# Six-layer Perceiver kernel: an expert layer that takes a tile's output products ahead of its hidden products, with the weights split during the sigmoid layer

## The chip, the core and the metric

The kernel runs on one core of one Trainium2 chip. The metric is the device time of one execution in microseconds (us), the median over several runs. Smaller is better.

## What is computed

A residual stream x of 128 x 32 = 4096 tokens of width 256 passes six layers, each applied to a layer normalisation of x and added back: cross attention with a softmax, a state space layer, a feed-forward layer with quantized numbers, cross attention with a sigmoid, self-attention, and a layer of eight experts. The change touches the last three:

```python
# L1_xattn: 128 batches, 32 queries against 257 context rows, 16 heads of 16
scores = jax.nn.sigmoid(jnp.einsum('blhd,bshd->bhls', q, k))
o = jnp.einsum('bhls,bshd->blhd', scores, v).reshape(B, L, E);  return o @ Wo.T
# L1_attn: the 32 tokens of a batch against each other
attn = jnp.einsum('bhid,bhjd->bhij', q, k) * scale + phi_bias(L)[None, None]
out = jnp.einsum('bhij,bhjd->bhid', jax.nn.softmax(attn, axis=-1), v)
# L1_ffn: each token goes to the one expert of its largest route probability
routes = jnp.argmax(route_prob, axis=-1)
for e in range(8):
    h = jax.nn.gelu(t @ w1[e] + b1[e]);  y = h @ w2[e] + b2[e]
    out = jnp.where((routes == e)[:, None], y, out)
out = out * route_prob_max[:, None]
```

## The kernel before

All of x lies in on-chip memory (`xres`) as 32 tiles of 128 tokens x 256. Each layer is a block in which five engines run hand-ordered programs of their own: PE (matrix products and transposes), ACT, DVE, POOL and SP, which only starts transfers. Each program is a loop over tiles or batches that calls small functions in a fixed order; semaphores say when a result is there. Products are made of fp16 pairs: a value v is split into hi = fp16(v), on ACT, and lo = fp16(v - hi), on DVE or POOL, and a product is the sum of hi x hi, hi x lo and lo x hi. Weights are scaled by WS = 64 first.

**Expert weights.** The eight experts have two matrices each, 16 pieces of 128 x 2048 numbers. Split, they fill W, [128, 16, 2, 2048] in fp16. The first AHEAD = 8 pieces are split in the self-attention, the others in sort_tokens.

**Sigmoid layer** (sigmoid_attention, L934). A turn takes one of 128 batches; a group is four of them. PE makes queries (x_psM), keys (x_psK, L1105), values (x_psV), scores (x_psS, L1199) and their product with the values (attend, x_psO, L1219). DVE takes, by turn, lo_k (L1385), lo_v (L1391), lo_pT (L1377, 128 x 1024), and once or twice per group lo_q and qx (L1358, L1361), the extract of the heads' own columns (L1398), lo_ob, the residual and the layer normalisation. POOL spreads the queries over a block diagonal (L1066), two operations per group, hi and lo, and splits the context (L1058). The next key product on PE waits for lo_k to have emptied x_psK.

**Self-attention** (self_attention, L2131). 32 tiles. Per tile PE makes queries, keys, values, scores, transposes of the probabilities and the attend (L2290, out a_psO, 48 products), which needs lo_pT (L2550) from DVE. DVE also does the maximum (L2533, L2538), lo_q or lo_v, count (L2578, the statistics of the rows), and at the end of each tile lo_w (L2572): a quarter piece, 128 x 512, of the expert weights. ACT does hi_w (L2461) at the end of its tile, and SP loads a whole piece (1 MB, L2223) every fourth tile. Every second tile DVE normalises two tiles (L182). POOL spreads the queries here too (L2235). The buffers of this layer lie in the half of W that is not yet in use.

**sort_tokens** (L2663). The router: for each of 32 tiles a normalisation (DVE for even tiles, POOL for odd), two transposes on PE (L2728), a copy on ACT (L2772), and two products into x_psL (L2734). PE transposes one tile ahead, over two buffers. Of the eight late pieces 0 to 3 are split in this loop, hi_w on ACT (L2760) at tiles 5, 13, 21, 29 and lo_w on DVE (L2811) at the tile behind each; pieces 4 to 7 after it, scaled (L2764) and rounded (L2767) on ACT, and subtracted on POOL (L2799). Then DVE works through a chain of small operations (L2834 to L2896) that ends in two tables: for each of 39 slots the owner (an expert) and for each row of a slot the token.

**expert_tiles** (L2899). 39 slots of 128 tokens. POOL gathers the rows (L3066), subtracts the low part of the hidden numbers (lo_hid, L3060) and scatters the result (L3074). DVE: normalise (L3099), lo_xn (L3105), add_bias (L3115, four operations per half), finish (L3123, L3126, L3130). ACT: hi_xn (L3003), take_bias (L3010), take_low (L3016), gelu (L3024), hi_hid (L3032). PE: transpose T (L2950, two products into psX), hidden H (L2966 and L2967, 32 products into psH, two halves), outputs O (L2978 and L2979, 16 products into psY). The order on PE is

```python
for c in range(U):                     # one slot s each
    transpose(s + 1); e[s + 1] = expert(pe, s + 1)   # reads the owner's number
    hidden(s, e[s])                                  # first products
    outputs(s - 1, e.pop(s - 1))                     # second products
```

and on DVE lo_xn(s+1), add_bias(s, 0), add_bias(s, 1), normalise(s+2), finish(s-1). T(s+1) waits for normalise(s+1), which in this order stands behind add_bias(s-1, 1); add_bias waits for take_low on ACT, and that for the products of H(s-1).

Of the kernel before, what the change touches and what calls it, by code (L numbers as in the profile page):

```python
# [933 lines left out]
def sigmoid_attention(nc, d, xres, con, norm):  # L934
# [4 lines left out]
    with ExitStack() as ctx:  # L939
# [73 lines left out]

        @block.sync
        def _(sync):
# [238 lines left out]
        def _(act):  # L1254
# [86 lines left out]
            hi_ob(LASTI, 1)  # L1341

        @block.vector
        def _(dve):
# [36 lines left out]
            def lo_k(i, c):  # L1381
# [749 lines left out]
def self_attention(nc, d, xres, con, norm, ahead):  # L2131
# [10 lines left out]
    with ExitStack() as ctx:  # L2142
# [10 lines left out]
        late = ahead.W[:, AHEAD:].rearrange("p n h f -> p (n h f)")  # L2153
        free = [0]

        def lent(dims, turns, axes):

            size, pairs = math.prod(dims.values()), []
            for _ in range(turns):
                pairs.append(tuple(late[:, free[0] + n * size:free[0] + (n + 1) * size].rearrange(axes, **dims) for n in range(2)))  # L2160
                free[0] += 2 * size
            return pairs
# [24 lines left out]
        w_in, w_hi, w_lo = sem("w_in"), sem("w_hi"), sem("w_lo")  # L2187
        stage = sb("stage", [P, PIECE], F32)
# [216 lines left out]
        def _(act):  # L2405
# [72 lines left out]
            def body(i):  # L2478
                for c in range(2 * U):
# [16 lines left out]
                    hi_w(i, c)  # L2496
# [3 lines left out]
        def _(dve):  # L2500
# [94 lines left out]
            def body(i):  # L2595
                for c in range(2 * U):
# [19 lines left out]
                    lo_w(i, c)  # L2616
# [7 lines left out]

class Ahead:
# [642 lines left out]
```

## Times and profile before

| | us |
|---|---|
| median of 3 runs | 2903.12 (2901.89 to 2906.99) |
| the profiled execution, its own time | 2901.02 |
| span of its profile | 2899.2 |
| PE busy | 2486.8 (86%) |
| DVE busy | 2180.6 (75%) |
| ACT busy | 1935.3 (67%) |
| POOL busy | 1614.3 (56%) |
| mean granted PE clock | 0.928 of full speed |

Shares are over the whole span; the stages differ. On the trace's clock the sigmoid layer's turns run from 1488 to 2106, the self-attention's from 2150 to 2490, sort_tokens from 2495 to 2590 and expert_tiles from 2591 to the end. In the rows the first number is the start in us, the second how long it took, and in brackets stands how long the engine was idle before it and what released it. Names are out<-in.

### The profile page before, as it was taken

Reading aid. Unit: us, or ns where it says so; the run is one execution under the profiler, and the core shown is the slowest. Engines: PE = TensorE matmul, PEld = TensorE weight load, DVE = VectorE, ACT = ScalarE, POOL = GpSimd, SP = SyncE. Lnnn points to the kernel's source line nnn. Section 1 sums busy time; section 2 is a strip of 40 time slices with the busy share of each in tenths; the row PEclk is TensorE's granted clock in tenths of the full one; section 3 lists DMA queues with packets and bytes.
Section 4 is the critical chain, followed back from the end, with each engine's and each line's share of the span. In section 5 each row is a group of like instructions: output and inputs, shape, how many; then the busy total and the mean of one; then the engine's idle time right before and its main releaser. Section 6 shows DMA issues by size and latency. Waiting matters only on the chain. (4 is left out here: it accounts for less than half of the span.)

```text
span 2899.2 us, 97754 instructions
## 1 busy us (share of the span) xinstructions
PE 2486.8 (86%) x38790; PEld 1920.0 (66%) x38790; DVE 2180.6 (75%) x4939; ACT 1935.3 (67%) x4320; POOL 1614.3 (56%) x1709
## 2 busy tenths in 40 slices
PE   3999999999928999976969999999947777639997
PEld 2777777777715777753548888888736666526665
DVE  4899999999947999974367777777658888456665
ACT  2788888888838999943447777777735555335554
POOL 3776777777534555520056766666436566435554
PEclk9999999999958999997989999999969889559999
DMA  5222222222100000000022221222011111221110
GB/s 155 64 75 70 70 71 83 70 70 71 31 15 1 1 1 1 1 15 17 1 86 68 68 63 57 68 68 68 19 36 35 37 43 44 84 65 36 38 38 29
DMA packets 123292, 140.20 MB, mean 48 GB/s; under 512 B 17184, under 2 KB 115264, under 8 KB 120672
## 3 DMA queue, kind: packets, MB, share of 16 engines
q1 hardware_dynamic: 114992, 123.60, 14.2%
q0 software_dynamic: 3744, 10.31, 1.2%
q8 instruction: 316, 5.18, 0.8%
q14 instruction: 128, 1.05, 0.1%
q10 hardware_dynamic: 4112, 0.07, 0.1%
HBM read 123.78 MB, written 10.16 MB: 46 GB/s over the span
## 5 line engine op out<-in xcount | busy, mean ns | idle before, releaser
L2081 DVE TENSOR_TENSOR_SCAN m_s<-m_a,m_psBx 128x2048 f32<-128x2048 f32 x64 | 282.7, 4417 | 21.6 <-PE m_psBx L1856 18.8
L1377 DVE SCALAR_TENSOR_TENSOR x_pTl<-x_psS,x_pTh 128x1024 f16<-128x1024 f32 x128 | 156.7, 1224 | 174.1 <-ACT x_pTh L1285 174.1
L676 ACT ACTIVATE x_prob<-x_prob,x_low 128x257 f32<-128x257 f32 x512 | 254.4, 513 | 5.2 <-DVE x_low L802 3.5
L1867 PE MATMUL m_psS<-m_s,all_ident 128*128 128x256 f32 x1024 | 237.3, 385 | 0.9 <-DVE m_s L2081 0.9
L1867 PEld LDWEIGHTS m_psS<-m_s,all_ident 128*128 128x128 f32 x1024 | 190.2, 191 | 42.8 <-issue 18.2
L802 DVE CUSTOM_DVE_ANT_0 x_prob<-x_psS,x_masked,x_prob 128x256 f32<-128x256 f32 x512 | 216.1, 477 | 1.6 <-PE x_psS L558 1.4
L1988 ACT ACTIVATE m_a<-m_dt,m_rate 128x248 f32<-128x248 f32 x512 | 205.8, 489 | 5.0 <-DVE m_s L2081 4.6
L691 ACT ACTIVATE x_kh<-x_psK,x_bk 128x256 f16<-128x256 f32 x256 | 107.3, 470 | 131.7 <-PE x_psK L442 131.7
L817 DVE SCALAR_TENSOR_TENSOR x_pTl<-x_psT,x_pTh 128x512 f16<-128x512 f32 x256 | 163.4, 679 | 0.5 <-ACT x_pTh L684 0.5
L2966 PE MATMUL e1t_psH<-e1t_xnp,ea_w 128*128 128x256 f16 x624 | 159.8, 284 | 2.3 <-issue 0.5
L1066 POOL TENSOR_TENSOR x_qbdh<-x_qh,all_mask4h 128x1024 f16<-128x1024 f16 x32 | 60.6, 1893 | 181.6 <-DVE x_ql L1358 181.6
L2290 PE MATMUL a_psO<-ea_w 128*64 128x128 f16 x1536 | 98.5, 264 | 71.8 <-DVE ea_w L2550 71.8
L2235 POOL TENSOR_TENSOR ea_w<-ea_w,all_mask4h 128x1024 f16<-128x1024 f16 x64 | 121.3, 1899 | 61.5 <-DVE ea_w L2511 61.5
L1058 POOL TENSOR_TENSOR x_ctxl<-x_ctx,x_ctxh 128x512 f16<-128x512 f32 x128 | 149.4, 1167 | 10.6
L1298 ACT ACTIVATE x_vh<-x_psV 128x512 f16<-128x512 f32 x128 | 76.4, 597 | 116.8 <-PE x_psV L1105 116.8
L347 POOL TENSOR_TENSOR x_ctxl<-x_ctx,x_ctxh 128x512 f16<-128x512 f32 x128 | 148.4, 1159 | 10.7
L442 PE MATMUL x_psK<-x_ctxh,x_wkh 128*128 128x256 f16 x512 | 141.2, 276 | 6.2 <-POOL x_ctxl L347 5.0
L2290 PEld LDWEIGHTS a_psO<-ea_w 128*64 128x64 f16 x1536 | 92.6, 138 | 80.8 <-DVE ea_w L2550 80.8
L1279 ACT ACTIVATE x_psS<-x_psS 128x1024 f32<-128x1024 f32 x128 | 129.0, 1008 | 24.3 <-PE x_psS L1199 24.3
L1105 PE MATMUL x_psK<-x_ctxh,x_wkh 128*128 128x256 f16 x512 | 141.2, 276 | 3.9 <-POOL x_ctxl L1058 3.6
L3060 POOL TENSOR_TENSOR e1t_hidl<-e1t_g,e1t_hidh 128x512 f16<-128x512 f32 x78 | 93.0, 1192 | 92.3 <-ACT e1t_hidh L3032 89.6
L3115 DVE SCALAR_TENSOR_TENSOR all_xres<-e1t_psH,e1t_bias,all_xres 128x128 f32<-128x128 f32 x312 | 87.9, 344 | 74.2 <-ACT all_xres L3016 37.4
(552 smaller groups left out, 10071.3 us busy)
## 6 DMA issues: line engine op xcount, KB each, us to landing
x_ctx<-in_ctxT SPq DMA_DIRECT2D x64, 1024.0 KB, 6.1
x_mraw<-in_mask SPq DMA_DIRECT2D x128, 128.5 KB, 2.8
a_stage<-in_L_ffn_w SPq DMA_DIRECT2D x8, 1024.0 KB, 5.0
e1r_stage<-in_L_ffn_w SPq DMA_DIRECT2D x8, 1024.0 KB, 5.1
all_xres<-in_x SPq DMA_DIRECT2D x1, 4096.0 KB, 14.5
x_vxr<-x_vx SPq DMA_DIRECT2D x128, 32.0 KB, 3.6
e_x<-all_xres SPq DMA_DIRECT2D x32, 128.0 KB, 2.0
x_vxr<-x_vx SPq DMA_DIRECT2D x96, 8.0 KB, 2.3
```

Source lines behind the costliest of these rows:

```text
L347: pool.tensor_tensor(lo[:, j], src, hi[:, j], ALU.subtract).then_inc(ctx_split, 1)
L442: last = pe.matmul(out, a, b, start=m == 0, stop=m == len(prods) - 1)
L676: act.activation(prob[c % 4][:, h, :], prob[c % 4][:, h, :], ACT.Exp, bias=low[c % 4][:, h:h + 1], scale=-1.0, accum_out=sm[c % 2][:, h:h ...
L802: dve.tensor_tensor_reduce(prob[c % 4][:, h, 0:LAST], psS[:, to:to + LAST], masked[gp][:, j, 0:LAST], -SC, prob[c % 4][:, h, LAST:S2], ALU ...
L817: dve.scalar_tensor_tensor(turned(pT[c % 2][1], r), strip_of(psT, r), PS, turned(pT[c % 2][0], r), ALU.mult, ALU.subtract).then_inc(pt_lo, 1)
L1058: pool.tensor_tensor(lo[:, j], src, hi[:, j], ALU.subtract).then_inc(ctx_split, 1)
L1377: dve.scalar_tensor_tensor(pT[c % 4][1][:].rearrange("p r k n -> p (r k n)"), psS[c % 2][:], PS, pT[c % 4][0][:].rearrange("p r k n -> p ( ...
L1867: last = pe.matmul(psS[:, h * ST:(h + 1) * ST], con["ident"][:], S[h][:, :, m, :], start=m == 0, stop=m == NS - 1)
L1988: last = act.activation(A[h][:, :, m, 1:T], dt[c % 2][:, h, :].rearrange("p (b t) -> p b t", t=T)[:, :, 1:T], ACT.Exp, scale=rate[:, h, m: ...
L2081: dve.tensor_tensor_scan(rows(S), rows(A), psBx[:], 0.0, ALU.mult, ALU.add).then_inc(scan_done, 1)
L2290: last = pe.matmul(out, a, b, start=m == 0, stop=m == len(prods) - 1)
L2966: pe.matmul(at, wh, x[:, :, cc, :], start=cc == 0, stop=False)
```

## The change

1. The eight early pieces are split in the sigmoid layer, a quarter piece per group, instead of in the self-attention. SP loads the quarter (256 KB) in each group, ACT does hi_w at the group's turn 3, DVE does lo_w at turn 1, behind qx and ahead of the extract; the last two lo_w stand at the layer's end. W is allocated ahead of the sigmoid layer, whose larger buffers now lie in the half of W that is not in use. In the self-attention load, hi_w and lo_w are gone.
2. sort_tokens transposes two tiles ahead, over three buffers. Pieces 0, 2, 4 go by DVE (tiles 8, 18, 28), 1 and 3 by POOL (tiles 13, 23), 5, 6 and 7 by POOL behind the loop. ACT's scale and rounding of pieces 6 and 7 come ahead of the copy that it makes for the token table.
3. expert_tiles is written out over the slots, with three buffers for the hidden numbers. PE takes the outputs of slot s-2 ahead of the hidden products of slot s. finish and scatter are for slot s-2.

```diff
@@ sigmoid_attention @@
+            def load_w(q):
+                wait(sync, w_lo, q - 1)
+                sync.dma_start(stage[q % 2][:], d["L1_ffn_w"][q // 4][:, quarter(q)]).then_inc(w_in[q % 2], 16)
...
                     load_vx(i, gp)
+                    if i * 2 + gp:
+                        load_w(i * 2 + gp - 1)
...
+            def hi_w(q):
+                act.wait_ge(w_in[q % 2], (q // 2 + 1) * 16)
+                act.activation(experts_w[:, q // 4, 0, quarter(q)], stage[q % 2][:], ACT.Copy, scale=WS).then_inc(w_hi, 1)
...
+                    if j == 3 and i * 2 + c // 4:
+                        hi_w(i * 2 + c // 4 - 1)
...
+            def lo_w(q):
+                dve.wait_ge(w_hi, q + 1)
+                dve.scalar_tensor_tensor(experts_w[:, q // 4, 1, quarter(q)], stage[q % 2][:], WS,
+                                         experts_w[:, q // 4, 0, quarter(q)], ALU.mult, ALU.subtract).then_inc(w_lo, 1)
...
+                    if j == 1 and i * 2 + c // 4 > 1:
+                        lo_w(i * 2 + c // 4 - 2)
...
+            lo_w(NT - 2)
+            lo_w(NT - 1)
@@ self_attention @@
-                if g % 4 == 0:
-                    wait(sync, w_lo, g)
-                    sync.dma_start(stage[:], d["L1_ffn_w"][g // 4]).then_inc(w_in, 16)
-                if g:
-                    keep_rows(sync, g - 1)
-            keep_rows(sync, NT - 1)
+                keep_rows(sync, g)
...
-                    hi_w(i, c)
...
-                    lo_w(i, c)
@@ sort_tokens @@
+            transpose(1)
             for t in range(NT):
-                if t + 1 < NT:
-                    transpose(t + 1)
+                if t + 2 < NT:
+                    transpose(t + 2)
                 logits(t)
...
-                if t % 8 == 5:
-                    hi_w(t // 8)
+                if t % 5 == 1 and t // 5 in (1, 3, 5):
+                    scale_w(t // 5)
+                if t % 5 == 3 and t // 5 < 6:
+                    hi_w(t // 5)
...
-            scale_w(LATE - BY_POOL)
+            for k in (6, 7):
+                scale_w(k)
+                hi_w(k)
             act.wait_ge(tile_ready, 1)
             act.activation(named[:, :, 1, :], oh_tile, ACT.Copy, scale=row[:]).then_inc(row_ready, 1)
-            for k in range(LATE - BY_POOL + 1, LATE):
-                scale_w(k)
...
+                if t in (13, 23):
+                    lo_w((t - 8) // 5)
+            for k in (5, 6, 7):
+                lo_w(k)
...
-                if t % 8 == 6:
-                    lo_w(t // 8)
+                if t in (8, 18, 28):
+                    lo_w((t - 8) // 5)
@@ expert_tiles @@
-        hid = [(sb(f"hidh{n}", [P, FC, P], F16), sb(f"hidl{n}", [P, FC, P], F16)) for n in range(2)]
+        hid = [(sb(f"hidh{n}", [P, FC, P], F16), sb(f"hidl{n}", [P, FC, P], F16)) for n in range(3)]
...
+            for s in range(SLOTS + 2):
+                if s + 1 < SLOTS:
+                    transpose(s + 1)
+                    e[s + 1] = expert(pe, s + 1)
+                if s >= 2:
+                    for k in range(FC):
+                        outputs(s - 2, e[s - 2], k)
+                if s < SLOTS:
+                    for k in range(FC):
+                        hidden(s, e[s], k)
```

Line numbers of the kernel after are larger by 13 to 29 in these functions, and W is called ew_w there instead of ea_w.

On PE in the expert tiles, at the end of one slot's work and the begin of the next (psX the transposes, psH the hidden products, psY the outputs; TENSOR_LOAD reads the owner), before:

```order
L2978 MATMUL e1t_psY0<-ea_w,e1t_hidh0 128x512
L2979 MATMUL e1t_psY0<-ea_w,e1t_hidl0 128x256
L2950 MATMUL e1t_psX<-all_ident,e1t_xn1 128x128 x2
L2941 TENSOR_LOAD e1_owner
L2941 ISA x2
L2966 ISA
L2966 MATMUL e1t_psH0<-e1t_xnp0,ea_w 128x256
```

and after, where the same engine comes from the hidden products to the transposes and goes on to outputs, and, lower, from the outputs to the next hidden products:

```order
L2978 MATMUL e1t_psH1<-e1t_xnp1,ew_w 128x128
L2965 MATMUL e1t_psX<-all_ident,e1t_xn1 128x128 x2
L2954 TENSOR_LOAD e1_owner
L2954 ISA x2
L2987 ISA
L2987 MATMUL e1t_psY0<-ew_w,e1t_hidh2 128x512
...
L2988 MATMUL e1t_psY0<-ew_w,e1t_hidl2 128x256
L2977 ISA
L2977 MATMUL e1t_psH0<-e1t_xnp0,ew_w 128x256
```

The transposes stood behind the outputs and ahead of the hidden products; now they stand behind the hidden products and ahead of the outputs.

On DVE in the sigmoid layer, one stretch of a group (names as above), before:

```order
L1358 TENSOR_TENSOR x_ql<-x_psM,x_qh 128x256
L1361 TENSOR_TENSOR x_qx<-x_psM,x_kx 128x128 x2
L1398 SCALAR_TENSOR_TENSOR x_oT<-x_psO,all_mask,x_oT 128x2x64
L1391 TENSOR_TENSOR x_vl<-x_psV,x_vh 128x512
L1377 SCALAR_TENSOR_TENSOR x_pTl<-x_psS,x_pTh 128x1024
```

and after:

```order
L1378 TENSOR_TENSOR x_ql<-x_psM,x_qh 128x256
L1381 TENSOR_TENSOR x_qx<-x_psM,x_kx 128x128 x2
L1409 SCALAR_TENSOR_TENSOR ew_w<-x_stage,ew_w 128x512
L1423 SCALAR_TENSOR_TENSOR x_oT<-x_psO,all_mask,x_oT 128x2x64
L1416 TENSOR_TENSOR ew_w<-x_psV,ew_w 128x512
L1397 SCALAR_TENSOR_TENSOR ew_w<-x_psS,ew_w 128x1024
```

lo_w (L1409) has come between qx and the extract; the keys, values and probabilities have moved into W and so are called ew_w.

On DVE in the self-attention, from lo_ob of one tile to the maximum of the next, before:

```order
L2566 SCALAR_TENSOR_TENSOR a_obl<-a_o,a_obh 128x256
L2525 TENSOR_TENSOR ea_w<-a_psXV,ea_w 128x512
L2578 BN_STATS ea_stats<-all_xres 128x6
L2572 SCALAR_TENSOR_TENSOR ea_w<-a_stage,ea_w 128x512
L2533 SCALAR_TENSOR_TENSOR a_prob<-a_psS,all_phi 128x256 x2
```

and after:

```order
L2570 SCALAR_TENSOR_TENSOR a_obl<-a_o,a_obh 128x256
L2529 TENSOR_TENSOR ew_w<-a_psXV,ew_w 128x512
L2576 BN_STATS ea_stats<-all_xres 128x6
L2537 SCALAR_TENSOR_TENSOR a_prob<-a_psS,all_phi 128x256 x2
```

lo_w (L2572) is gone from ahead of the maximum.

## Rows read from the trace of the kernel before

**Rows 1.** Busy time by stretch: sigmoid layer, self-attention, expert tiles.

```profile
core 0: us, PE busy (x) PEld busy (x) DVE busy (x) ACT busy (x) POOL busy (x), PEclk, DMA share, GB/s
1530.00:2070.00 540.00, 539.02 (x11715) 440.07 (x11715) 382.12 (x618) 405.20 (x647) 362.06 (x310) 1.00 0.21 62
2160.00:2450.00 290.00, 220.30 (x3437) 186.03 (x3439) 238.57 (x434) 165.50 (x302) 177.50 (x137) 0.89 0.11 35
2620.00:2880.00 260.00, 257.29 (x1783) 170.17 (x1782) 160.36 (x460) 144.08 (x284) 152.37 (x140) 1.00 0.12 36
```

**Rows 2.** Timeline of one group of the sigmoid layer: DVE, POOL and PE.

```profile
1806.29 1.89 POOL L1066 TENSOR_TENSOR x_qbdh<-x_qh,all_mask4h 128x1024 f16<-128x1024 f16 x1 [5.94 <-DVE x_ql L1358]
1806.53 0.34 DVE L1398 SCALAR_TENSOR_TENSOR x_oT<-x_psO,all_mask,x_oT 128x128 f32<-128x128 f32 x1
...
1808.98 1.22 DVE L1377 SCALAR_TENSOR_TENSOR x_pTl<-x_psS,x_pTh 128x1024 f16<-128x1024 f32 x1 [1.52 <-ACT x_pTh L1285]
...
1810.82 0.68 DVE L1385 TENSOR_TENSOR x_kl<-x_psK,x_kh 128x512 f16<-128x512 f32 x1
...
1811.64 0.27 PE L1105 MATMUL x_psK<-x_ctxh,x_wkh 128*128 128x256 f16 x1
```

**Rows 3.** Self-attention: groups by line, one tile's users, timeline, one stretch as rows 1.

```profile
L2572 DVE SCALAR_TENSOR_TENSOR ea_w<-a_stage,ea_w 128x512 f16<-128x512 f32 x31 | 41.6, 1342 | 0.0
...
L2572 DVE SCALAR_TENSOR_TENSOR ea_w<-a_stage,ea_w x32: 666/676/2271, 2171.0 to 2492.3; 128x512 f16<-128x512 f32 x32
...
L2290 PE MATMUL a_psO<-ea_w 128*64 128x128 f16 x1536 | 98.5, 264 | 71.8 <-DVE ea_w L2550 71.8
...
2332.52 2.29 PE L2290 MATMUL a_psO<-ea_w 128*64 128x128 f16 x48 [1.69 <-DVE ea_w L2550]
...
2300.48:2304.20 3.72, 3.72 (x49) 3.63 (x50) 1.81 (x4) 0.63 (x1) 3.72 (x4) 0.57 0.10 35
...
2312.94 1.47 DVE L182 TENSOR_SCALAR a_xn<-all_xres,all_mean,all_rstd 128x256 f32<-128x256 f32 x2
```

**Rows 4.** Timeline of sort_tokens: PE, DVE and POOL.

```profile
2512.92 0.69 PE L2728 MATMUL e1r_psX<-all_ident,e1r_xn 128*128 128x128 f32 x2 [1.36 <-DVE e1r_xn L2815]
...
2547.07 0.42 DVE L2834 TENSOR_TENSOR e1r_lg<-e1r_psL,ea_s_bias 128x256 f32<-128x256 f32 x1
...
2555.35 4.57 DVE L2853 TENSOR_TENSOR_SCAN e1r_inc<-e1r_go_on,e1r_tot 128x256 f32<-128x256 f32 x1
...
2572.93 8.08 POOL L2799 TENSOR_TENSOR ea_w<-e1r_stage,ea_w 128x2048 f16<-128x2048 f32 x2 [13.55 <-ACT ea_w L2767]
...
2577.07 3.98 DVE L2889 CAST e_owner<-e1r_own 128x39 int32<-128x39 f32 x1
...
2591.67 1.19 POOL L3066 DMA_INDIRECT e1t_row<-e_x,e_token  x1 [1.57 <-SPq L2904]
```

**Rows 5.** Timeline of the expert tiles: PE and DVE; the second as rows 1.

```profile
2604.19 0.69 PE L2950 MATMUL e1t_psX<-all_ident,e1t_xn 128*128 128x128 f32 x2 [2.17 <-DVE e1t_xn L3099]
2604.19:2607.40 3.21, 3.03 (x17) 2.16 (x18) 0.42 (x1) 2.66 (x6) 2.04 (x2) 0.50 0.00 0
...
2609.23 0.39 PE L2978 MATMUL e1t_psY<-ea_w,e1t_hidh 128*128 x1
...
2611.03 0.41 DVE L3099 TENSOR_SCALAR e1t_xn<-e1t_row 128x256 f32<-128x256 f32 x1
...
2611.84 0.38 PE L2950 MATMUL e1t_psX<-all_ident,e1t_xn 128*128 128x128 f32 x2
...
2612.39 0.28 PE L2966 MATMUL e1t_psH<-e1t_xnp,ea_w 128*128 128x256 f16 x1 [0.16 <-issue]
...
2869.25 0.38 PE L2950 MATMUL e1t_psX<-all_ident,e1t_xn 128*128 128x128 f32 x2
...
2876.48 0.27 PE L2966 MATMUL e1t_psH<-e1t_xnp,ea_w 128*128 128x256 f16 x1
...
2879.47 0.39 PE L2978 MATMUL e1t_psY<-ea_w,e1t_hidh 128*128 x1
```

More of the change, by code:

```diff
@@ L1341, in _ @@
             hi_ob(LASTI, 1)
+            hi_w(NT - 1)
         @block.vector
@@ L2151, in parts @@
             return [(sb(f"{name}h{n}", shape, F16), sb(f"{name}l{n}", shape, F16)) for n in range(turns)]
[L2153 to L2162, printed above, removed]
+        lent = Lent(ahead.W)
         xn = sb("xn", [P, 2, D], F32)
@@ L2995, in _, with hidden @@
-            run(pe, body)
+            def hidden(s, e, k):
+                x, half, at = xnp[s % 2], k // 4, psH[k // 4][:, k % 4]
+                if k == 0:
+                    pe.wait_ge(xn_lo, s + 1)
+                if k % 4 == 0:
+                    wait(pe, h_done, (s - 1) * FC + 4 * (half + 1))
+                for cc in range(C):
+                    wh, wl = (W[:, bass.ds(e * 2, 1), n, (cc * FC + k) * P:(cc * FC + k + 1) * P].rearrange("p a n -> p (a n)")
+                              for n in range(2))
+                    pe.matmul(at, wh, x[:, :, cc, :], start=cc == 0, stop=False)
+                    last = pe.matmul(at[:, 0], wl, x[:, 0, cc, :], start=False, stop=cc == C - 1)
+                if k % 4 == 3:
+                    last.then_inc(h_mm, 1)
@@ L3050, in _ @@
-            run(act, body)
+                    wait(act, y_mm, s - 2)
+                act.activation(hid[s % 3][0][:, four(half), :], g[s % 2][:, four(half), :], ACT.Copy).then_inc(hid_hi, 1)
+            hi_xn(0)
+            take_bias(0)
+            for s in range(SLOTS):
+                if s + 1 < SLOTS:
+                    hi_xn(s + 1)
+                take_low(s, 0)
+                take_low(s, 1)
+                for half in range(2):
+                    gelu(s, half)
+                    hi_hid(s, half)
+                if s + 1 < SLOTS:
+                    take_bias(s + 1)
@@ L3089, in _, with gather, lo_hid @@
-            run(pool, body)
+            def gather(s):
+                wait(pool, o_done, s - U + 1)
+                pool.indirect_dma_start(row[s % U][:], None, x_dram, bass.IndirectOffsetOnAxis(ap=token[:, s:s + 1], axis=0))\
+                    .then_inc(row_in[s % U], 16)
+            def lo_hid(s, half):
+                pool.wait_ge(hid_hi, s * 2 + (half + 1))
+                if half == 0:
+                    wait(pool, y_mm, s - 2)
+                pool.tensor_tensor(hid[s % 3][1][:, four(half), :], g[s % 2][:, four(half), :], hid[s % 3][0][:, four(half), :],
+                                   ALU.subtract).then_inc(hid_lo, 1)
@@ new lines, in scatter @@
+            def scatter(s):
+                pool.wait_ge(o_done, s + 1)
+                wait(pool, put[(s - 1) % U], ((s - 1) // U + 1) * 16)
+                pool.indirect_dma_start(out, bass.IndirectOffsetOnAxis(ap=token[:, s:s + 1], axis=0), o[s % 4], None)\
+                    .then_inc(put[s % U], 16)
+            for s in range(EARLY):
+                gather(s)
+            for s in range(SLOTS + 2):
+                if s + EARLY < SLOTS:
+                    gather(s + EARLY)
+                if s < SLOTS:
+                    lo_hid(s, 0)
+                    lo_hid(s, 1)
+                if s >= 2:
+                    scatter(s - 2)
@@ L3148, in _ @@
-            run(dve, body)
+                wait(dve, put[(s - 4) % U], ((s - 4) // U + 1) * 16)
+                dve.scalar_tensor_tensor(o[s % 4], yb[:], r[:, PROB:PROB + 1], r[:, 0:D], ALU.mult, ALU.add).then_inc(o_done, 1)
+            normalise(0)
+            normalise(1)
+            lo_xn(0)
+            for s in range(SLOTS + 2):
+                if s + 1 < SLOTS:
+                    lo_xn(s + 1)
+                if s < SLOTS:
+                    add_bias(s, 0)
+                    add_bias(s, 1)
+                if s + 2 < SLOTS:
+                    normalise(s + 2)
+                if s >= 2:
+                    finish(s - 2)
```

320 lines of the change are left out of this document (110 added, 210 removed).

## The prediction

> **What bounds the kernel now.** I read the busy shares by stage first, since an average over the program hides which engine ends each stage. The three layers ahead of the sigmoid attention are not touched. In the sigmoid layer PE is busy 539.0 of 540 us, so whatever delays PE there is paid in full; in the expert tiles it is busy 257.3 of 260; both run at a granted clock of 1.00 [rows 1]. In the self-attention PE is not the bound: its attend (48 products, L2290) stands idle 71.8 us in 32 tiles, 2.24 each, every time for lo_pT on DVE, and is itself busy 98.5/32 = 3.08 us where the fastest takes 2.29 [rows 3]. So the self-attention goes by DVE's order of work, the sigmoid layer and the tiles by PE's. The timelines of one turn of each stage then say what stands directly ahead of PE's next step.
>
> The sum is made against the profiled execution (2901.0 us); the median of the runs stands 2.1 above it, and I add that at the end.
>
> **The sigmoid layer: eight pieces are split here.** Of the 32 groups of four batches 31 get a 256 KB load on SP's queue behind load_vx and a hi_w on ACT, and 30 a lo_w on DVE. ACT is busy 405 of 540 and DVE 382 [rows 1], and nothing on ACT is waited for at turn 3, so the load and hi_w cost nothing; if that cover were gone, hi_w, of lo_w's size, would cost 31 x 0.68 = 21 us. lo_w is different by its place. It stands between qx and the extract (L1398, started 1806.53), and POOL has just begun a spread (L1066, 1806.29, 1.89 us) that ends at 1808.18 [rows 2]. In the self-attention the same lo_w has a median of 0.676 but a maximum of 2.271 and a mean of 1.342 [rows 3]: beside a spread it takes as long as the spread leaves it no port. I therefore let it start to move at 1808.18 and end 0.59 later (0.68 less the 0.09 by which neighbours on DVE overlap), at 1808.77, and the extract starts 2.24 late. DVE had been idle 1.52 before lo_pT (L1377), which swallows that much, and 0.72 arrives at lo_k (L1385): it ends at 1812.22 instead of 1811.50. The keys of the next batch began on PE at 1811.64, 0.14 behind it, so they start 0.58 late [rows 2]. PE has no slack to win it back: 30 x 0.58 = 17.4, and the two lo_w that stand at the layer's end 1.2. **+18.6**. Bounds: +1.2 if lo_w stays at 0.68 (DVE's 1.52 of idle covers it), and about +75 if a second spread of POOL also goes ahead of it (30 x (0.58 + 1.89)); I take the middle mechanism, for which the 2.271 is the nearest row.
>
> A rule of the Trainium skill speaks on this (SBUF — State Buffer, "Who interferes with whom"): VectorE and GpSimd share one pair of ports under an exclusive lock, so that one of them waits for the whole instruction of the other. By that rule the term is the +18.6; if lo_w's two SBUF inputs did not need the shared port it would be +1.2.
>
> **The self-attention: the split goes.** 31 lo_w of 1.342 us leave DVE, less 0.09 of overlap each: -39. The attend is then waited for less. One with a short idle time ahead of it (1.69, at 2332.52) kept 2.29 us; another (2300.48) ran 3.72 at a granted clock of 0.57 [rows 3]. With the gaps at 1.7 or less I let 28 attends fall from their mean of 3.08 to 2.29: -22. DVE's order then has no hole left for the two normalisations of every second tile (L182, 1.47 [rows 3]): I let 0.6 of each, that was hidden, show, 15 times: +9. **-52**, between -36 (only lo_w, with the norm shown) and -61 (nothing comes back). ACT's hi_w was behind hi_ob and no one waited for it: nothing. The rows of x are still written out by SP, no longer behind a wait on w_lo: nothing.
>
> **Sorting the tokens.** The loop of 32 transposes and logits ends at 2547.07; in it PE waits four times, some 2 us in all each, at a late lo_w or hi_w (one wait is 1.36 [rows 4]). Two tiles ahead instead of one, and pieces spread over ACT, DVE and POOL, should hide about half: -4.9 (0 to -8). The DVE chain behind it, from 2547.07 to 2581.05, is held three times while POOL splits a piece: the scan over 256 columns takes 4.57, where an addition over as many takes 0.42, and the last of the three, a cast of 39 elements, 3.98 [rows 4]. Of the three pieces that POOL works beside this chain two are left: -3.4, one such hold less what the scan itself needs. The first gather (2591.67) comes 10.6 behind the chain's cast, because POOL splits until 1.57 before it, beginning 2572.93 with two pieces of 8.08 in all [rows 4]; the split of the last pieces now begins ahead of the chain's middle, so the gather comes 2.7 behind the cast: -7.9. Together **-16.2**, bounds -10 and -24.
>
> **The expert tiles.** The cyclic order of products stays H(s), O, H(s+1), O; what moves is the transpose T(s+1): it stood behind the outputs and now stands directly behind H(s-1), ahead of O(s-2). T needs normalise(s+1) on DVE, and that is queued behind add_bias(s-1, 1), which needs the whole of H(s-1) and ACT's take_low. Before, the 2.61 us of O (2609.23 to 2611.84) lay over just this wait [rows 5]. Now nothing does. From a turn of before: H ends 2609.23; normalise starts 2611.03 and takes 0.41, T follows 0.06 later, at 2611.50: PE stands idle **2.27** us. The rest of the turn: T to the next product 0.55 (2611.84 to 2612.39), O 2.61, and H directly behind O 2.99, as the one H in that place took (2876.48 to 2879.47). Every other H stands behind a T, and its turn leaves it 7.36 - 0.55 - 2.61 = 4.2, starved by PE's own sequencer, which now can run ahead during the wait and the outputs. Sum 2.27 + 0.55 + 2.61 + 2.99 = 8.42. Before: (2869.25 - 2604.19)/36 = 7.36 [rows 5]. **+1.06** per tile at full clock.
>
> Then the clock. The one T of the tiles that came after an idle time like this (2604.19, idle 2.17) ran 0.69 instead of 0.38, and the granted clock was 0.50 for 3.21 us from there [rows 5]; that is the lower of the two levels, 1.2 of 2.4 GHz. In the self-attention, behind idle times of 2.24 in the mean, the mean attend of 3.08 lies at (3.08 - 2.29)/(3.72 - 2.29) = 0.55 of the way to the slow one, and a slow one costs 1.43 [rows 3]. I take a share of 0.8 of the tiles, between 0.55 and the one of one here: +1.14. Period 9.56, 2.20 x 36 = **+79**. Bounds: +38 with the clock never falling, +96 with it falling in each tile (1.06 + 1.6, the half of 3.21). Hidden three deep and finish one tile later change no wait on this chain; POOL's lo_hid has a whole turn more, which was never short.
>
> **Sum** 18.6 - 52 - 16.2 + 79 = +29: 2901.0 + 29 = 2930, and 2.1 for the median: **2932 us**.
>
> **Rivals.** (A) **The clock stays at 2.4 GHz in the tiles**: PE would be busy 6.1 of 8.4 us, while in the self-attention, where it falls, it is idle 70 of 290 us in more than this one gap [rows 1]. Against it stands the one row at 2604.19. Then the tiles cost +38 and the whole is 2901.0 - 11.6 + 2.1 = **2891, faster**. It decides by the share of slow tiles: the other terms give -49.6, so the tiles may cost 1.38 each; 1.06 is geometry, and 0.32 of clock is a share of 0.22. Chance 0.17. The Trainium skill (TensorE: Matmul & The Clock Gate, "Why this matters for your kernels") asks only for idle gaps shorter than a length that none of ours reaches; by that rule this rival would hold, but the slow attends of this case stand behind such gaps too. (B) **lo_w in the sigmoid layer is hidden** (it gets in before the spread, or shares the port): +1.2, total **2915**. For it: DVE's 1.52 of idle; against: 2.271. Chance 0.12. (C) **H behind O stays at 4.2** (PE's sequencer is late there too, and the 2.99 was a tail with no owner to read): 1.2 x 36 = +43, **2975**. For it: only one row shows 2.99. Chance 0.06. (D) The change does not do what its words say: it does; order of instructions and diff agree that O precedes H in each turn. But the clock of the self-attention may not come back (-52 becomes -30): **2954**, chance 0.08. My forecast keeps 0.57.
>
> **How the numbers follow.** About 0.2% (5.8 us) is what a measurement of this kernel can tell from no change. Faster: A and a small part of B with better sorting, 0.20. Same (2897 to 2909): the stretch between A and B, 0.06. Slower: the rest, 0.74. The range has to reach A's side, since that alone holds 0.17, and D's: 2885 to 2960. The forecast's own range is 2914 to 2952.
>
> **What would show it.** In the tiles: an idle time of about 2.3 before e1t_psX, ended by e1t_xn, in some 36 tiles; H at 2.99; a turn of 8.4 at full clock and nearly 10 otherwise; a stage clock below 1.00. In the self-attention: attends of 2.29, DVE L182 next to the path, a turn near 8.7 instead of 10.4 (31 turns from 2171.0 to 2492.3 [rows 3]). In the sigmoid layer: lo_w near 2.2 and PE below 539 of 540. In sorting: first gather 16 us nearer to the stage's begin. It would be wrong if the tiles' T finds its input ready (then normalise was not behind add_bias), if lo_w stays at 0.68, or if the tiles' clock reads 1.00.

## The result, and the profile after

The kernel after takes 2949.08 us (median of 4 runs, 2948.77 to 2952.67), the kernel before in the same session 2905.05. The ratio is 1.0155, with a 95% interval of 1.0138 to 1.0173: it is slower, by 44 us between the medians. The profiled execution took 2949.06 us, 48.0 more than that of before, over a span of 2947.3.

The stages can be told apart by marks that both traces have: the first score product of the self-attention, the first logits product of sort_tokens, the first gather, the end. From the views of single tiles, before (the first number behind the three durations is the first start):

```profile
L2290 PE MATMUL a_psS<-ea_w x1536: 172/173/188, 2151.1 to 2472.1; 64*128 64x32 f16 x192
L2734 PE MATMUL e1r_psL<-ea_sw,e1r_xnT x128: 221/361/383, 2503.1 to 2546.5; 128*128 128x8 f32 x128
```

and after:

```profile
L2300 PE MATMUL a_psS<-ew_w x1536: 172/173/204, 2166.3 to 2440.0; 64*128 64x32 f16 x192
L2752 PE MATMUL e1r_psL<-ea_sw,e1r_xnT x128: 221/361/379, 2469.9 to 2509.2; 128*128 128x8 f32 x128
```

| from | to | before | after | difference | forecast |
|---|---|---|---|---|---|
| start | a_psS | 2151.1 | 2166.3 | +15.2 | +18.6 |
| a_psS | e1r_psL | 352.0 | 303.6 | -48.4 | -52 |
| e1r_psL | first gather | 88.6 | 72.8 | -15.8 | -16.2 |
| first gather | end of the span | 307.5 | 404.6 | +97.1 | +79 |
| sum | | 2899.2 | 2947.3 | +48.1 | +29 |

The first row holds 0.85 us by which the layers ahead of the sigmoid layer happened to end earlier, so that layer itself cost 16.0. The busy times by stretch, after, with the columns of [rows 1], which they answer to (the third stretch lies in the expert tiles):

```profile
1530.00:2070.00 540.00, 528.19 (x11422) 429.87 (x11406) 419.88 (x631) 409.39 (x659) 362.88 (x299) 1.00 0.26 75
2160.00:2440.00 280.00, 224.42 (x3864) 186.88 (x3862) 225.04 (x446) 173.21 (x307) 199.35 (x152) 0.95 0.05 16
2600.00:2800.00 200.00, 147.72 (x992) 93.63 (x992) 84.30 (x259) 81.73 (x160) 87.89 (x80) 0.84 0.09 28
```

PE, which had next to no idle time in the sigmoid layer and the tiles, now has 12 us in 540 and 52 in 200, and its granted clock in the tiles is 0.84 where it was 1.00. DVE's share in the tiles has fallen too: no engine is the bound there. The stage goes by a chain across engines.

**The expert tiles.** PE's timeline of one turn, after (in brackets the idle time and DVE's normalise, L3087, that ends it):

```profile
2662.96 0.44 PE L2965 MATMUL e1t_psX<-all_ident,e1t_xn 128*128 128x128 f32 x2 [2.17 <-DVE e1t_xn L3087]
2663.82 0.39 PE L2987 MATMUL e1t_psY<-ew_w,e1t_hidh 128*128 x1 [0.42 <-DVE e1t_yb L3111]
2668.11 0.27 PE L2977 MATMUL e1t_psH<-e1t_xnp,ew_w 128*128 128x256 f16 x1
2673.09 0.44 PE L2965 MATMUL e1t_psX<-all_ident,e1t_xn 128*128 128x128 f32 x2 [2.17 <-DVE e1t_xn L3087]
```

From the outputs' first product to that of H are 4.29 us, where [rows 5] had 2.61 for the same 16 products; the granted clock over these 4.29 us is 0.60. H itself takes 2.81 (2668.11 to 2673.09, less 2.17), against the 2.99 and the 4.2 of [rows 5]. The chain behind it: H ends at 2670.92, ACT takes the low parts from 2670.95 to 2671.55, DVE's additions end at 2672.71, its normalise runs from 2672.63 to 2673.03, and T starts at 2673.09. The idle time ahead of T is 2.17 in every turn, and the view of the waits from 2600 to 2880 (us in all, times, the longest) has it as:

```profile
PE e1t_psX L2965 <- DVE e1t_xn L3087: 60.8, 28, 2.2
```

Two turns of 36 kept the full clock. In one of them the outputs took 2.61 (2704.40 to 2707.01) and the turn 8.49 (2703.49 to 2711.98):

```profile
2703.49 0.44 PE L2965 MATMUL e1t_psX<-all_ident,e1t_xn 128*128 128x128 f32 x2 [2.17 <-DVE e1t_xn L3087]
2704.40 0.39 PE L2987 MATMUL e1t_psY<-ew_w,e1t_hidh 128*128 x1 [0.47 <-DVE e1t_yb L3111]
2707.01 0.27 PE L2977 MATMUL e1t_psH<-e1t_xnp,ew_w 128*128 128x256 f16 x1
...
2711.98 0.44 PE L2965 MATMUL e1t_psX<-all_ident,e1t_xn 128*128 128x128 f32 x2 [2.17 <-DVE e1t_xn L3087]
```

The other, from 2853.74 to 2862.39, took 8.65, with outputs of 2.61 too; its H ended 3.00 behind its first product instead of 2.80. In the other 34 the outputs took 3.7 to 4.29, and the mean turn is 10.0.

The short idle time ahead of the outputs (0.42 above, 11.2 us in 26 turns) is put down to finish on DVE (L3111). But O(s-2) needs y_taken of a slot that was finished a whole turn earlier, so this can't be its cause. A later run shows what it is.

**The sigmoid layer.** DVE, POOL and PE's attend in one group, lo_w over the layer, and PE's waits from 1530 to 2070:

```profile
1812.59 1.90 POOL L1079 TENSOR_TENSOR ew_w<-x_qh,all_mask4h 128x1024 f16<-128x1024 f16 x1 [3.49 <-DVE x_ql L1378]
...
1812.83 2.21 DVE L1409 SCALAR_TENSOR_TENSOR ew_w<-x_stage,ew_w 128x512 f16<-128x512 f32 x1
1814.45 2.34 POOL L1079 TENSOR_TENSOR ew_w<-x_ql,all_mask4h 128x1024 f16<-128x1024 f16 x1
1814.96 0.34 DVE L1423 SCALAR_TENSOR_TENSOR x_oT<-x_psO,all_mask,x_oT 128x128 f32<-128x128 f32 x1
...
1815.51 0.55 PE L1232 MATMUL x_psO<-ew_w 128*32 128x64 f16 x48 [0.36 <-issue]
...
1815.82 1.21 DVE L1397 SCALAR_TENSOR_TENSOR ew_w<-x_psS,ew_w 128x1024 f16<-128x1024 f32 x1
...
L1409 DVE SCALAR_TENSOR_TENSOR ew_w<-x_stage,ew_w x32: 681/2208/2210, 1537.3 to 2122.3; 128x512 f16<-128x512 f32 x32
...
PE x_psO L1232 <- issue: 11.7, 30, 0.6
```

lo_w starts 0.24 behind POOL's spread and ends 0.55 behind its end; its median is 2.208 us. The idle time ahead of lo_pT (L1397), 1.52 in [rows 2], is gone. The second spread, 1.89 before, takes 2.34: it was held in its turn, by lo_w, which ends at 1815.04, 0.59 into it. lo_v (L1416), which reads one of its two inputs from where PE's products land (x_psV), took its usual 0.68 beside the same spread (from 1815.22).

PE is stopped ahead of the attend (L1232), and in this stretch only there. The profile names no releaser, but in the code the attend of every second batch waits for the extract to have emptied x_psO, and the extract ended at 1815.30, 0.21 ahead of it. From the product ahead of the attend (x_psM) to the attend are 1.01 us here (1814.50 to 1815.51) and 0.59 in the group of [rows 2] (1808.19 to 1808.78); from the attend to the next keys are 2.88 (to 1818.39) and 2.86. So the keys lost nothing more.

**The self-attention.** The attend's group, which answers to that of [rows 3]:

```profile
L2300 PE MATMUL a_psO<-ew_w 128*64 128x128 f16 x1536 | 83.0, 237 | 35.8 <-DVE ew_w L2554 35.7
```

Its idle time fell from 71.8 to 35.8, its busy time from 98.5 to 83.0: -36.0 and -15.5. Over the whole stage PE's idle time fell by 29.2 and its busy time by 19.2: the products beside the attend gained from the clock as well, and 6.3 us of idle time came back ahead of the output products (a_psY), which waited for lo_ob on DVE 28 times (18.1 us) instead of 14 (11.8).

**sort_tokens.** The marks of [rows 4], after:

```profile
2509.59 0.42 DVE L2860 TENSOR_TENSOR e1r_lg<-e1r_psL,ea_s_bias 128x256 f32<-128x256 f32 x1 [8.37 <-PE e1r_psL L2752]
...
2517.85 8.46 POOL L2816 TENSOR_TENSOR ew_w<-e1r_stage,ew_w 128x2048 f16<-128x2048 f32 x2 [7.43 <-ACT ew_w L2786]
2517.87 4.59 DVE L2879 TENSOR_TENSOR_SCAN e1r_inc<-e1r_go_on,e1r_tot 128x256 f32<-128x256 f32 x1
2522.49 3.84 DVE L2881 TENSOR_SCALAR e1r_cnt<-e1r_inc 128x8 f32<-128x8 f32 x1
...
2539.69 0.18 DVE L2915 CAST e_owner<-e1r_own 128x39 int32<-128x39 f32 x1
...
2542.74 1.19 POOL L3052 DMA_INDIRECT e1t_row<-e_x,e_token  x1 [16.43 <-SPq L2931]
```

The chain is held twice (4.59 and 3.84, beside POOL's two pieces) and not three times, the cast of the owners takes 0.18 instead of 3.98, and the gather stands 2.9 behind it instead of 10.6.

### The profile page after: what moved, and what is told of

It is laid out like the page before. It is cut to its first block and busy times, and to the rows that moved or that the text cites. A ratio compares the mean times of both kernels' runs of the same rounds, so it can differ in the third digit from the quotient of the medians.

```text
span 2947.3 us, 97775 instructions
## 1 busy us (share of the span) xinstructions
PE 2476.3 (84%) x38790; PEld 1901.1 (65%) x38790; DVE 2187.5 (74%) x4938; ACT 1941.6 (66%) x4321; POOL 1636.5 (56%) x1710
## 5 line engine op out<-in xcount | busy, mean ns | idle before, releaser
L1397 DVE SCALAR_TENSOR_TENSOR ew_w<-x_psS,ew_w 128x1024 f16<-128x1024 f32 x128 | 156.3, 1221 | 136.6 <-ACT ew_w L1298 136.6
L3059 POOL TENSOR_TENSOR e1t_hidl<-all_xres,e1t_hidh 128x512 f16<-128x512 f32 x78 | 94.5, 1212 | 202.0 <-ACT e1t_hidh L3033 199.5
L1118 PE MATMUL x_psV<-x_wvh,ew_w 128*128 128x256 f16 x1024 | 190.3, 274 | 0.0
L1118 PE MATMUL x_psK<-ew_w,x_wkh 128*128 128x256 f16 x1024 | 177.8, 276 | 3.5 <-POOL ew_w L1071 3.3
L2987 PE MATMUL e1t_psY<-ew_w,e1t_hidh 128*128 x312 | 158.9, 527 | 17.4 <-DVE e1t_yb L3111 15.3
L1071 POOL TENSOR_TENSOR ew_w<-x_ctx,ew_w 128x512 f16<-128x512 f32 x128 | 149.6, 1169 | 10.7
L347 POOL TENSOR_TENSOR x_ctxl<-x_ctx,x_ctxh 128x512 f16<-128x512 f32 x128 | 148.9, 1164 | 10.7
L2245 POOL TENSOR_TENSOR ew_w<-ew_w,all_mask4h 128x1024 f16<-128x1024 f16 x64 | 121.1, 1896 | 59.1 <-DVE ew_w L2515 59.1
L442 PE MATMUL x_psK<-x_ctxh,x_wkh 128*128 128x256 f16 x512 | 142.0, 277 | 5.7 <-POOL x_ctxl L347 5.0
L442 PE MATMUL x_psK<-x_ctxl,x_wkh 128*128 128x256 f16 x512 | 140.9, 275 | 0.0
```

The lines of the kernel that those rows point to most:

```text
L347: pool.tensor_tensor(lo[:, j], src, hi[:, j], ALU.subtract).then_inc(ctx_split, 1)
L442: last = pe.matmul(out, a, b, start=m == 0, stop=m == len(prods) - 1)
L1071: pool.tensor_tensor(lo[:, j], src, hi[:, j], ALU.subtract).then_inc(ctx_split, 1)
L1118: last = pe.matmul(out, a, b, start=m == 0, stop=m == len(prods) - 1)
L1397: dve.scalar_tensor_tensor(pT[c % 4][1][:].rearrange("p r k n -> p (r k n)"), psS[c % 2][:], PS, pT[c % 4][0][:].rearrange("p r k n -> p ( ...
L2987: pe.matmul(y[:], hid[s % 3][0][:, k, :], w, start=k == 0, stop=False)
```

## The experiments

Each was timed beside the kernel before, on the same chip. "After" is 2949.08 us.

### T behind the outputs again

```diff
+                if s >= 2:
+                    for k in range(FC):
+                        outputs(s - 2, e[s - 2], k)
                 if s + 1 < SLOTS:
                     transpose(s + 1)
                     e[s + 1] = expert(pe, s + 1)
-                if s >= 2:
-                    for k in range(FC):
-                        outputs(s - 2, e[s - 2], k)
```

> The kernel after, with one thing moved on PE in the expert tiles: the transposes T(s+1) stand behind the outputs O(s-2) again, ahead of the hidden products H(s). Theory (the place of T): O's 2.6 us lie over the wait for normalise again, so no idle time of 2.17 before T and a clock of 1.00. With H behind T limited by PE's sequencer as before the change (4.2 us) a tile takes 7.4 us and the whole about 2949 - 36 x 2.7 = 2852 us; if H keeps the 2.8 us it has behind O, 6.0 us and about 2800. Rival (outputs two slots late, ahead of the hidden products, cost by themselves, by buffers or by finish and scatter being late): a tile stays near 10.1 us and the whole near 2949.

Measured: 2852.51 us, ratio to before 0.9823 (0.9806 to 0.9839). That is 97 us less than after, from moving two transposes. One turn on PE:

```profile
2653.61 0.39 PE L2987 MATMUL e1t_psY<-ew_w,e1t_hidh 128*128 x1
2656.22 0.38 PE L2965 MATMUL e1t_psX<-all_ident,e1t_xn 128*128 128x128 f32 x2
2656.93 0.28 PE L2977 MATMUL e1t_psH<-e1t_xnp,ew_w 128*128 128x256 f16 x1 [0.32 <-issue]
2661.28 0.39 PE L2987 MATMUL e1t_psY<-ew_w,e1t_hidh 128*128 x1
```

There is no idle time ahead of T, the outputs take 2.61, and H, which stands behind T again, 4.35; the mean turn is 7.40. The rival falls: outputs two slots late, ahead of H, with finish and scatter later, cost nothing by themselves. The place of T, as long as DVE's order stays as it is, was the whole loss.

### The old tiles in the new kernel

The function expert_tiles of before, everything else as after.

> The kernel after, with the expert tiles of the kernel before (sigmoid layer, self-attention and sort_tokens as after). Theory (the stages add): only the 97 us that the tiles grew by come back: 2949 - 97 = 2852 us, 7.4 us per tile, clock 1.00. Rival (part of the 97 us is due to what the other stages leave behind, as W's new place or the earlier start): above 2865 us, and tiles longer than 7.6 us.

Measured: 2854.96 us, 0.9836 (0.982 to 0.9852), 94 less than after, 3 short of the 97 of the theory, with a mean turn of 7.48 instead of 7.35. But for these 3 us the stages add, as the table above has it, and the other parts of the change together are worth 49 us against the kernel before.

### normalise ahead of add_bias

```diff
+                if s + 2 < SLOTS:
+                    normalise(s + 2)
                 if s < SLOTS:
                     add_bias(s, 0)
                     add_bias(s, 1)
-                if s + 2 < SLOTS:
-                    normalise(s + 2)
```

> The kernel after, with one thing moved on DVE in the expert tiles: normalise(s+2) stands ahead of add_bias(s, 0) and not behind add_bias(s, 1). PE's order is that of the kernel after. Theory (T waits for add_bias by way of DVE's order alone): T finds its input ready, the 2.17 us of idle go, the clock stays at 1.00. If PE's sequencer keeps up, a tile takes 0.5 to 0.9 (T) + 2.6 (O) + 2.8 (H) = 6.0 to 6.3 us and the whole about 2813 us; if it does not, about 7.4 us and 2852. Rival (T waits for something else, such as psX or lo_xn, or ACT's chain becomes the wait): a tile above 8 us, the whole above 2875.

Measured: 2812.38 us, 0.9687 (0.9671 to 0.9703); 137 less than after, with PE's order untouched. One turn:

```profile
2639.47 0.41 PE L2965 MATMUL e1t_psX<-all_ident,e1t_xn 128*128 128x128 f32 x2
2640.45 0.39 PE L2987 MATMUL e1t_psY<-ew_w,e1t_hidh 128*128 x1 [0.57 <-issue]
2643.06 0.27 PE L2977 MATMUL e1t_psH<-e1t_xnp,ew_w 128*128 128x256 f16 x1
2645.70 0.30 PE L2965 MATMUL e1t_psX<-all_ident,e1t_xn 128*128 128x128 f32 x1
```

6.23 us here, 6.29 in the mean (6.1 to 6.5), against 7.36 before, as the theory has it where the sequencer keeps up. So the new order on PE is the better one, as long as T does not wait: from H's first product to the next T are 2.64 us here (up to 2.91 in other turns), where H behind T takes 4.2 to 4.5. It was DVE's queue that did not go with it.

### PE kept busy in the gap

```diff
+            def fill(s):
+                for k in range(16):
+                    pe.matmul(psF[:, 0:D], W[:, 0, 0, 0:P], W[:, 1, 0, 0:D], start=True, stop=True)
...
                 if s + 1 < SLOTS:
+                    if s:
+                        fill(s)
                     transpose(s + 1)
```

> The kernel after, with 16 products of 128 x 256 in fp16 that no one reads (weights times weights, into a bank of their own) on PE between H(s-1) and T(s+1), where it is idle for 2.17 us; 16 x 0.11 us = 1.8 us. Theory (O takes 4.29 instead of 2.61 us because the clock falls after the idle time): clock 1.00, O at 2.6, a tile at 8.45, the whole about 2949 - 34 x 1.68 = 2892 us. Rival (O is long for another reason: its weights, PE's sequencer, a port): O stays near 4.3, a tile at 10.1 or more, the whole 2949 or more. The output is that of the reference.

Measured: 2899.55 us, 0.9981 (0.9972 to 0.9991), 49.5 less than after, by more work. T comes no earlier:

```profile
2639.32 0.44 PE L2966 MATMUL e1t_psX<-all_ident,e1t_xn 128*128 128x128 f32 x2 [0.60 <-DVE e1t_xn L3094]
2640.19 0.39 PE L2988 MATMUL e1t_psY<-ew_w,e1t_hidh 128*128 x1 [0.43 <-DVE e1t_yb L3118]
2642.80 0.27 PE L2978 MATMUL e1t_psH<-e1t_xnp,ew_w 128*128 128x256 f16 x1
2645.62 1.91 PE L2995 MATMUL e1t_psF<-ew_w 128*128 128x256 f16 x16
2647.95 0.44 PE L2966 MATMUL e1t_psX<-all_ident,e1t_xn 128*128 128x128 f32 x2 [0.42 <-DVE e1t_xn L3094]
```

The outputs take 2.61 in every turn, at a granted clock of 1.00: what made them 4.29 was the clock. The turn is 8.63, where the expectation took 8.45; after itself has 8.49 and 8.65 in the two turns that kept their clock. In 36 turns that is 6 of the 7.5 us by which the time stands above the 2892 of the theory, and it lies in H: its last product ends 2.99 behind its first one (2642.80 to 2645.79) where it is 2.81 in the slow turns of after, and T follows that end by 2.16, as there. Why H is longer was not tried.

So the clock is 50 to 55 us of the 97 by which the tiles grew: the filler gives back 49.5, and what the outputs of after took above 2.61 each adds up to 55. The other 42 to 47 are the longer turn at full clock.

### Half of the filler

As above with `range(8)`.

> The kernel e4_filler (2900 us) with 8 instead of 16 products that no one reads in the 2.17 us: 0.9 us of them and about 1.3 us of idle time behind. T comes no earlier than in the kernel after. Theory (a gap of 1.3 us is short enough for the clock): as e4_filler, a tile at 8.6 us, 2900 us, clock 1.00. Rival (PE must be kept busy over the whole gap): O at 4.3 in most tiles, above 2930 us. The output is that of the reference.

Measured: 2914.91 us, 1.0046 (1.0028 to 1.0065). Neither expectation holds. Between a turn at full clock and one that isn't, by their outputs:

```profile
2642.23 0.44 PE L2966 MATMUL e1t_psX<-all_ident,e1t_xn 128*128 128x128 f32 x2 [1.39 <-DVE e1t_xn L3094]
2643.19 0.39 PE L2988 MATMUL e1t_psY<-ew_w,e1t_hidh 128*128 x1 [0.52 <-DVE e1t_yb L3118]
2647.23 0.42 PE L2978 MATMUL e1t_psH<-e1t_xnp,ew_w 128*128 128x256 f16 x1
...
2652.44 0.44 PE L2966 MATMUL e1t_psX<-all_ident,e1t_xn 128*128 128x128 f32 x2 [1.29 <-DVE e1t_xn L3094]
```

This turn's outputs took 4.04; the next one's, behind a gap of 1.29, 2.61. In 11 of 37 turns they were slow, at 1.4 to 1.6 us each some 16 us, which is the difference of 15.4 to the full filler. In these turns of 8.6 us a gap of 1.3 to 1.5 us was followed by the lower clock in about every third one; the gap of 2.17 of after in nearly all, that of 0.4 to 0.7 of the full filler in none. So the theory that a gap of 1.3 us is short enough falls, and so does the rival, by which most tiles should have been slow.

### normalise between the halves

```diff
                 if s < SLOTS:
                     add_bias(s, 0)
-                    add_bias(s, 1)
                 if s + 2 < SLOTS:
                     normalise(s + 2)
+                if s < SLOTS:
+                    add_bias(s, 1)
```

> The kernel after, with normalise(s+2) on DVE between add_bias(s, 0) and add_bias(s, 1). Four of the eight additions leave the path to T: PE's idle time should shrink from 2.17 to about 1.0 us. Theory (the clock falls only behind the longer gaps; in the self-attention gaps of 1.7 kept it): clock 1.00, O 2.6, a tile 1.0 + 0.9 + 2.6 + 2.8 = 7.3 us, the whole about 2949 - 36 x 2.75 = 2850 us. Rival (any gap in each tile lowers the clock): O stays at 4.3, a tile at 9.0, about 2910 us.

Measured: 2844.86 us, 0.9799 (0.9783 to 0.9816).

```profile
2640.87 0.44 PE L2965 MATMUL e1t_psX<-all_ident,e1t_xn 128*128 128x128 f32 x2 [0.80 <-DVE e1t_xn L3087]
2641.82 0.39 PE L2987 MATMUL e1t_psY<-ew_w,e1t_hidh 128*128 x1 [0.52 <-issue]
2644.43 0.27 PE L2977 MATMUL e1t_psH<-e1t_xnp,ew_w 128*128 128x256 f16 x1
2648.15 0.44 PE L2965 MATMUL e1t_psX<-all_ident,e1t_xn 128*128 128x128 f32 x2 [0.92 <-DVE e1t_xn L3087]
```

All outputs take 2.61, behind gaps of 0.7 to 0.9 (one of 1.3), and a turn 7.2 to 7.3: the theory holds, and the rival, by which any gap in each tile lowers the clock, falls. Taking 1.3 us out of the gap gave 2.8 us per turn, because the clock came with it.

### lo_w at another place in the sigmoid layer

Built on the kernel with normalise ahead of add_bias.

```diff
                     lo_v(i, c)
+                    if j == 1 and i * 2 + c // 4 > 1:
+                        lo_w(i * 2 + c // 4 - 2)
                     lo_pT(i, c)
...
-                    if j == 1 and i * 2 + c // 4 > 1:
-                        lo_w(i * 2 + c // 4 - 2)
```

> The kernel e3_norm_first (2812 us), with lo_w in the sigmoid layer moved on DVE from behind qx to between lo_v and lo_pT of the same turn, where DVE was idle for 1.56 us and POOL idle as well. Theory (lo_w is 2.2 us long because a spread of POOL holds it, and that delay reaches PE): lo_w takes 0.68, is covered by the idle time ahead of lo_pT, and the layer's cost of 16 us falls to the 1.2 of its end: 2797 us. Rival (the 16 us come from something else of the split, the 256 KB loads, hi_w on ACT or buffers lying in W): lo_w is short and the whole stays near 2812.

Measured: 2797.32 us, 0.9634 (0.9618 to 0.965), the fastest here; 15.1 less than its base. lo_w over the layer, and the busy times of the layer's stretch, as in [rows 1]:

```profile
L1409 DVE SCALAR_TENSOR_TENSOR ew_w<-x_stage,ew_w x32: 681/681/684, 1532.3 to 2104.8; 128x512 f16<-128x512 f32 x32
```

```profile
1530.00:2070.00 540.00, 539.43 (x11693) 440.79 (x11692) 399.72 (x649) 416.97 (x676) 360.99 (x309) 1.00 0.27 78
```

All 32 take 0.68, PE's waits ahead of the attend are gone (0.2 us in all), it is busy 539.4 of 540 again, and of the 16.0 us that the split of eight pieces cost the layer about 1 is left. The loads, hi_w and the buffers in W cost nothing that can be seen.

### The owner read behind the outputs

Built on the last one: on PE, `e[s + 1] = expert(pe, s + 1)` stands behind the outputs.

> The kernel e5_lo_w_early, with PE's read of the owner's number moved from behind T(s+1) to behind the outputs, ahead of the hidden products. Theory (the 0.5 us between T and O are PE's sequencer at that read, with nothing queued ahead of it): O follows T at once, 0.5 x 37 = 18 us less than e5_lo_w_early, about 2779 us. Rival (PE's sequencer as a whole is the bound of a tile, 42 instruction fetches and address computations): the time turns up again as shorter cover elsewhere, H longer than 2.8, the gain below 5 us.

Measured: 2798.15 us, 0.9631 (0.9615 to 0.9647): no difference.

```profile
2606.14 0.41 PE L2965 MATMUL e1t_psX<-all_ident,e1t_xn 128*128 128x128 f32 x2
2606.38 0.38 PE L2987 MATMUL e1t_psY<-ew_w,e1t_hidh 128*128 x1
2608.99 0.27 PE L2977 MATMUL e1t_psH<-e1t_xnp,ew_w 128*128 128x256 f16 x1
2612.36 0.41 PE L2965 MATMUL e1t_psX<-all_ident,e1t_xn 128*128 128x128 f32 x2
```

From T to O are 0.24 instead of some 0.9 (0.88 to 1.19 in its base), so it was the owner read, and not finish, to which the profile of the kernel after puts it down. But from H to the next T are 3.37 (3.3 to 3.6) instead of 2.6 to 2.9, and the mean turn is 6.29 as it was 6.30. The rival holds: the time moved with the instruction. What now bounds a tile is most likely PE's sequencer as a whole, but that was not tried by itself.

### lo_w's operation back in the self-attention

```diff
+            def dummy():
+                dve.scalar_tensor_tensor(duml[:], dum[:], WS, dumh[:], ALU.mult, ALU.subtract)
...
                         count(i, c)
+                    dummy()
```

> The kernel after, with an operation of lo_w's form and size (128 x 512, f32 and fp16 in, fp16 out) put back in lo_w's place on DVE in the self-attention, on scratch data that no one reads; no load, no hi_w. Theory (the 48 us that the self-attention gained are DVE's lo_w on the path to the attend, with the clock that falls in the longer gaps): nearly all comes back, 2949 + 48 = 2997 us, the attend behind 2.2 us of idle again and slower than 2.29. Rival (the load of 1 MB, hi_w on ACT and SP's wait had a part in it): less than 35 us come back. The output is that of the reference.

Measured: 2999.07 us, 1.0326 (1.0309 to 1.0343), 50 more than after. The attend's and the operation's groups:

```profile
L2302 PE MATMUL a_psO<-ew_w 128*64 128x128 f16 x1536 | 101.5, 269 | 70.5 <-DVE ew_w L2556 70.5
L2580 DVE SCALAR_TENSOR_TENSOR a_duml<-a_dum,a_dumh 128x512 f16<-128x512 f32 x32 | 42.3, 1323 | 0.0
```

Idle and busy time of the attend are back near what [rows 3] show (71.8 and 98.5), and the operation on scratch data takes 1.32 us where lo_w took 1.34. The load of 1 MB, hi_w and SP's wait had no part in the 48 us.

### The old sort_tokens

The function sort_tokens of before, everything else as after.

> The kernel after, with sort_tokens of the kernel before. Theory (the new split order and two tiles ahead gave 16 us, and nothing later depends on it): 2949 + 16 = 2965 us. Rival (the gain in sort_tokens is only the earlier first gather, and is lost again at the first slots): below 2955.

Measured: 2963.83 us, 1.0199 (1.0181 to 1.0216), 14.8 more than after. The gain of that stage stands by itself.

## Why the prediction was right, and where its sizes were off

**Sign and cause: right.** T directly behind H exposes the way through take_low, add_bias and normalise. I had 2.27 us of idle time and 8.42 per turn at full clock; the trace has 2.17, and 8.49 in a turn that kept the clock. Inside that, H behind O took 2.80 in this turn where I had 2.99, and from T to O 0.9 where I had 0.55: the owner read, whose cover by queued work I had taken over from the turn of before. These errors cancelled, which is luck: in the other turn at full clock, and in all turns of the filler, H took the 2.99 or 3.00, and the turn was 8.63 to 8.65.

**The clock in the tiles: the term that was too small.** I took a share of 0.8 and a price of 1.43. The share was 34 of 36, and the price 1.64 (10.13 less 8.49). The price was taken from the self-attention, from one attend of 2.29 us; why an attend loses less than the outputs was not tried, and for the share of 0.8 I had no more than two cases to lie between. [Rows 5] had the better row: 3.21 us at 0.50, a price of 1.6, which I had used for the upper bound alone. With 0.94 x 1.64 the term would have been (1.06 + 1.54) x 36 = +94. That is 3 short of the +97 measured, and 15 of the 19 us between +29 and +48. The tiles as a whole are 18 of the 19; the self-attention gave 3.6 less than I had and the first stretch cost 3.4 less, and these two cancel. Rival A, a clock that stays, is refuted by the outputs of 4.29 us and by the filler.

**The sigmoid layer: right in the hold and in size, wrong in the path to PE**, +16.0 against +18.6. lo_w took 2.21, the extract came late, and moving lo_w away gave back 15.1. But I let the delay go on by lo_pT and lo_k to the keys, 0.58 per group. It reaches PE earlier, at the attend, which waits for the extract itself: the idle time there is 0.39 each (11.7 in 30), and at the keys there is none. From the layer's first keys to its last are 15.3 us more than before, about 0.5 for each of the 30 groups; that this is near my 0.58, by another path, is luck. By the rule of the Trainium skill that I weighed (SBUF — State Buffer, "Who interferes with whom") the whole instruction of one engine shuts out the other; the trace agrees, with 2.21 beside a spread and 0.68 with POOL idle.

**The self-attention: right**, -48.4 against -52. Less idle time gave 29.2, where I had 39 less 9, and the clock 19.2 instead of 22: the mean attend is still 83.0/32 = 2.59 and not 2.29. Against the 9 that I gave back stand 6.3 us of new idle time ahead of the output products; whether the normalisations are behind them was not traced. My bound of -36 there was a wrong sum: only lo_w, with the norm shown, is -39 + 9 = -30, as rival D has it.

**The other rivals.** B falls with lo_w's 2.21, C with H's 2.8 to 3.0 behind the outputs; of D's 22 us of clock all but 3 came back.

**sort_tokens: right term by term.** The loop's end moved by 4.3 relative to its first product (I had 4.9), the DVE chain lost one hold of three, and the gather follows the cast by 2.9 (I had 2.7).

## What to carry to other kernels

When work is moved on one engine so that it no longer lies over a wait, look at what stands ahead of the awaited operation in the *other* engine's queue: one line moved on DVE turned a loss of 45 us into a gain of 92 (against the kernel before as timed beside that run). Price an idle time of PE twice, once by its length and once by the clock of the products behind it, and take the second from a row with the same kind of work behind the gap. An operation on DVE that reads two operands from on-chip memory belongs where POOL is idle; 0.68 or 2.21 us was a matter of its place in the queue.

## What the runs showed of the hardware that I had not expected

The same 32 products took 4.2 to 4.5 us behind the short transposes, 2.6 to 3.0 behind 2.6 us of outputs, and 3.3 to 3.6 when one register read was put ahead of them, all at full clock. The profile names no other engine there; that it is PE's sequencer, which computes the expert's place in W from the number read and can run ahead only while other products are queued, is my reading, and a kernel with fixed addresses was not tried. A filler of useless products made a kernel 49.5 us faster. And a gap of 1.3 to 1.5 us was followed by the lower clock in 11 of 37 turns, so neither always nor never; what in a turn decides it was not tried.
